# Moving the collection of y, the centring and the skip to TensorE and ScalarE, and two products to VectorE

## The edit

VectorE's three additions into y (`add_y`), its subtraction of the mean (`tail_centre`) and its skip (`add_skip`) are gone. TensorE begins the accumulation in y_ps with a matmul by the identity of what y has so far (or by diag(Ds) of the input, in the first direction), takes the centring as one matmul by the matrix `centre` in the place of the mean's matmul, and adds the skip with one more matmul; ScalarE copies the three results out of PSUM. VectorE takes `silu` and `tail_norm` from GpSimd. The constant row in `prep_delta` is a matmul of 3 rows of bf16 in the place of 128 rows of fp32.

```diff
@@ TensorE @@
                     pe.wait_ge(p_s, done(PAIRS, T.t(off), 2 * k + 1))
                     if k == 0:
                         pe.wait_ge(yev, done(1, T.t(off - 1)))
+                        passing(pe, "pe")
+                        if T.q(off) == 0:
+                            pe.matmul(Y, Ds_d[:], inputs(T, off), start=True, stop=False)
+                        else:
+                            past, y = gathered(T, off)
+                            pe.matmul(y, ident[:], past, start=True, stop=False)
                     for g in range(NG):
                         mm = pe.matmul(y_ps[g * DG:(g + 1) * DG, 0:CH], sum_n[:],
                                        prod[:, (2 * k + g // 2) % 4, g % 2, :],
-                                       start=(k == 0), stop=(k == NK - 1), tile_position=(0, g * DG))
+                                       start=False, stop=(k == NK - 1), tile_position=(0, g * DG))
...
-                    pe.matmul(S, neg_log[:], ones[:, 0:1].to_broadcast([P, CH]), start=True, stop=False)
+                    pe.matmul(S, neg_log[:], ones_b[:], start=True, stop=False)
...
-                    pe.matmul(M, ones_di[:], ya[:, bass.ds(c * CH, CH)], start=True, stop=True)\
+                    pe.matmul(M, centre[:], ya[:, bass.ds(c * CH, CH)], start=True, stop=True)\
...
-                    pe.matmul(m_ps[0:DM, 0:CH], w_out[:], yg[:], start=True, stop=True).then_inc(l_out, 1)
+                    skip = xs[:, slot, :].rearrange("p (h w) -> p h w", w=WP)[:, :, 1:1 + W]
+                    pe.matmul(m_ps[0:DM, 0:CH], skip_d[:], skip, start=True, stop=False)
+                    pe.matmul(m_ps[0:DM, 0:CH], w_out[:], yg[:], start=False, stop=True).then_inc(l_out, 1)
@@ ScalarE @@
+                def add_y(T, off):
+
+                    act.wait_ge(y_mm, done(NK, T.t(off), NK - 1))
+                    if T.q(off) == 0:
+                        act.wait_ge(l_yc, done(1, T.u * NC + T.chunk(off)))
+                    passing(act, "act")
+                    to, y = gathered(T, off)
+                    act.copy(to, y).then_inc(yev, 1)
+
+                def tail_centre(v, c):
+                    act.wait_ge(l_mean, done(1, v))
+                    passing(act, "act")
+                    act.copy(yc[:, bass.ds(c * CH, CH)], M).then_inc(l_yc, 1)
+
+                def add_skip(v, slot):
+                    act.wait_ge(l_out, done(1, v))
+                    act.wait_ge(b_store, 16 * v)
+                    act.copy(bo[:, slot, :], m_ps[0:DM, 0:CH]).then_inc(l_bo, 1)
...
                     decay(T, 0, 4)
+                    add_y(T, -1)
                     prep_delta(T, 2)
                     decay(T, 0, 5)
                     carry(T, 1)
...
                     decay(T, 0, 7)
                     carry(T, 2)
+                    if T.i == 0:
+                        tail_centre(v, T.c)
                     if T.i == 1:
                         tail_rs(v)
+                    if T.i == 3:
+                        add_skip(v, T.par())
                     decay(T, 1, 0)
@@ GpSimd @@
-                    if T.i == 1:
-                        tail_norm(v, T.c)
                     product(T, 7)
-                    if T.i == 2:
-                        silu(v + NC, T.c)
@@ VectorE @@
                     scan(T, 0)
                     scan_input(T, 0, 1)
                     scan(T, 1)
-                    add_y(T, -1)
+                    if T.i == 2 and T.c > 0 or T.i == 3 and T.c == 0:
+                        silu(T.u * NC + NC + (T.n - 2 * NC - 1), (T.n - 1) % NC)
                     scan(T, 2)
                     scan_input(T, 0, 2)
                     scan(T, 3)
                     scan(T, 4)
                     prep_du(T, 2)
                     scan(T, 5)
-                    if T.i == 0:
-                        tail_centre(v, T.c)
                     scan(T, 6)
-                    if T.i == 3:
-                        add_skip(v, T.par())
                     scan_input(T, 1, 0)
+                    if T.i == 1:
+                        tail_norm(v, T.c)
                     scan(T, 7)
...
+                dve.tensor_scalar(centre[:], ident[:], 1.0 / DI, None, ALU.subtract)
```

More of the change, by code:

```diff
@@ L228, in build @@
             zeroed = sem("zeroed")
+            split = sem("split")
             f_load = [sem("f_load0"), sem("f_load1")]
@@ L630, in build @@
             xc_pad = sb("xc_pad", [P, LP], scope=s)
-            xs = sb("xs", [DM, 2, 8 * WP], scope=s)
+            xs = sb("xs", [P, 2, 8 * WP], scope=s)
             xN = sb("xN", [P, L], scope=s)
@@ L655, in build @@
             neg_ident = sb("neg_ident", [P, P], scope=s)
-            neg_log = sb("neg_log", [P, P], scope=s)
+            log3 = sb("log3", [P, 4], scope=s)
+            log3b = sb("log3b", [P, 3], BF16, scope=s)
+            neg_log = sb("neg_log", [3, P], BF16, scope=s)
+            ones_b = sb("ones_b", [3, CH], BF16, scope=s)
+            centre = sb("centre", [P, P], scope=s)
+            Ds_d = sb("Ds_d", [P, P], scope=s)
+            skip_d = sb("skip_d", [P, DM], scope=s)
             ex = s.enter_context(nc.psum_tensor("ex", [P, 2, 1024], F32))
@@ L708, in state, with gathered @@
                 return hb[:, k, 1:NG * TW + 1].rearrange("p (g c) -> p g c", c=TW)[:, :, 0:CH]
+            def gathered(T, off):
+                q, c = T.q(off), T.chunk(off)
+                p = natural(q, c)
+                if q in (0, 2):
+                    return ya[:, bass.ds(p * CH, CH)], Y
+                return (ya[:].rearrange("p (h w) -> p w h", w=W)[:, bass.ds(p * 8, 8), :],
+                        Y.rearrange("p (w h) -> p w h", h=H))
             @block.sync
@@ L718, in load_skip @@
                     sp.wait_ge(l_bo, done(1, v - 1))
-                    sp.dma_start(xs[:, slot, :], d["xn"][bass.ds(((u + (UNITS - 1)) % UNITS) * DM, DM),
+                    sp.dma_start(xs[0:DM, slot, :], d["xn"][bass.ds(((u + (UNITS - 1)) % UNITS) * DM, DM),
                                                         bass.ds((c * 8 + 1) * WP, 8 * WP)]).then_inc(k_load, 16)
@@ L869, in tail_var, with tail_out @@
                     pe.matmul(M, ones_di[:], ysq[:], start=True, stop=True).then_inc(l_var, 1)
-                def tail_out(v, T=None):
+                def tail_out(v, slot, T=None):
                     m_free(T)
+                    pe.wait_ge(k_load, 16 * v + 16)
                     pe.wait_ge(l_bo, done(1, v - 1))
                     pe.wait_ge(l_yg, done(1, v))
-                    pe.matmul(m_ps[0:DM, 0:CH], w_out[:], yg[:], start=True, stop=True).then_inc(l_out, 1)
+                    skip = xs[:, slot, :].rearrange("p (h w) -> p h w", w=WP)[:, :, 1:1 + W]
+                    pe.matmul(m_ps[0:DM, 0:CH], skip_d[:], skip, start=True, stop=False)
+                    pe.matmul(m_ps[0:DM, 0:CH], w_out[:], yg[:], start=False, stop=True).then_inc(l_out, 1)
                 def m_read(T):
@@ L924, in body @@
                     if T.i == 3:
-                        tail_out(v, T)
+                        tail_out(v, T.par(), T)
                     sum_states(T, 0, 1)
@@ L930, in _ @@
                 pe.wait_ge(zeroed, 3)
+                pe.wait_ge(split, 10)
                 with pe.Fori(0, NC) as c:
@@ L966, in _ @@
                 pe.wait_ge(l_ln, done(1, UNITS * NC + (NC - 1)))
-                with pe.Fori(0, NC) as c:
-                    tail_out(c + UNITS * NC)
+                for c in range(NC):
+                    tail_out(UNITS * NC + c, c % 2)
             @block.scalar
@@ L1132, in _ @@
                 turns(act, body)
+                add_y(Turn(UNITS, 0, 0), -1)
+                with act.Fori(0, NC) as c:
+                    tail_centre(c + UNITS * NC, c)
                 with act.Fori(0, NC) as c:
@@ L1135, in _ @@
                     tail_rs(c + UNITS * NC)
-                with act.Fori(0, NC) as c:
-                    tail_affine(c + UNITS * NC, c)
+                for c in range(NC):
+                    tail_affine(UNITS * NC + c, c)
+                    add_skip(UNITS * NC + c, c % 2)
             @block.gpsimd
@@ L1162, in scan_input @@
                         .then_inc(dp_s, 1)
[L1164 to L1174, removed]
                 def body(T):
@@ L1187, in body @@
                     product(T, 6)
-                    if T.i == 1:
-                        tail_norm(v, T.c)
                     product(T, 7)
-                    if T.i == 2:
-                        silu(v + NC, T.c)
-                with pool.Fori(0, NC) as c:
-                    silu(c, c)
-                pool.wait_ge(x_s, done(1, NC - 1))
                 turns(pool, body)
-                with pool.Fori(0, NC) as c:
-                    tail_norm(c + UNITS * NC, c)
             @block.vector
@@ L1233, in prep_du, with silu, tail_norm @@
                     dve.tensor_tensor(st[:, 1, :], S, inputs(T, off), ALU.mult).then_inc(dt_u, 1)
-                def add_y(T, off):
```

(42 more changed lines are left out.)

## The program it belongs to

```
x = silu(depthwise_conv(x @ in_W) + conv_b)           # 128 channels
xs = [x, x transposed, x reversed, x transposed reversed]
delta = softplus(dt_W @ dts + dt_b);  B, C = x_proj_W @ xs
h = h * exp(delta * A) + (delta * u) * B              # 16 states per channel
y_k = sum_n(h * C) + xs_k * Ds_k
y = y_0 + reverse(y_2) + transpose(y_1 + reverse(y_3))
out = layernorm(y) @ out_W + skip_scale * x_branch
```

## Baseline

| what | value |
|---|---|
| time, median of 3 runs | 26127.91 us (26124.65 to 26133.35) |
| the profiled execution: its time, and its span | 26118.37 us, 26116.3 us |
| busy over the span: PE, DVE, ACT, POOL | 86%, 84%, 60%, 76% |
| the scan stage at 10000 to 11000 us, 44 rounds: DVE, POOL, PE, ACT busy | 963.35, 968.69, 833.38, 705.83 us |
| GpSimd's tail norm (L1174) in that stretch, mean of one | 1127 ns |
| ScalarE's copy of 128x448 from PSUM (L1029) in that stretch, mean of one | 528 ns |
| ScalarE's copy of 128x448 with a transposed read (L1077), mean of one | 1029 ns |
| from start to start of two fp32 matmuls of 128x448, clock granted in full / in half | 0.75 / 1.50 us |

### Its profile

How to read it: one execution, slowest core, us unless ns; L and a number is a source line. 1 busy time by engine, 2 the same in 40 slices (tenths; PEclk the granted TensorE clock), 3 DMA queues, 4 the chain that set the end, 5 groups by cost and what they waited for, 6 DMA issues and landing times. The chain is left out here.

```text
span 26116.3 us, 310023 instructions
## 1 busy us (share of the span) xinstructions
PE 22349.2 (86%) x68436; PEld 7812.9 (30%) x68436; DVE 21933.1 (84%) x14719; ACT 15581.3 (60%) x30555; POOL 19839.2 (76%) x10550
## 2 busy tenths in 40 slices
PE   9999999978888888888888888888888888888888
PEld 4444444422222222222222222222222222222223
DVE  4444444479999999999999999999999999999994
ACT  2222222266666666666666666666666666666665
POOL 0000000079999999999999999999999999999995
PEclk9999999988888888888888888888888888888888
DMA  0000000067777777777777777777777777777775
GB/s 17 15 15 15 15 15 15 15 132 151 150 150 150 151 152 150 151 151 151 150 150 150 151 151 150 150 150 150 151 150 150 150 151 151 150 151 150 151 150 136
DMA packets 2036558, 3202.18 MB, mean 123 GB/s; under 512 B 315096, under 2 KB 2025880, under 8 KB 2026016
## 3 DMA queue, kind: packets, MB, share of 16 engines
q1 hardware_dynamic: 2034720, 3182.87, 56.7%
HBM read 1402.39 MB, written 131.24 MB: 59 GB/s over the span
## 5 line engine op out<-in xcount | busy, mean ns | idle before, releaser
L1216 DVE TENSOR_TENSOR_SCAN hb<-ex,hb 128x898 f32<-128x898 f32 x7168 | 14263.9, 2013 | 356.8 <-ACT ex L981 356.7
L1147 POOL TENSOR_TENSOR prod<-hb,wb 128x896 f32<-128x896 f32 x7168 | 13694.9, 1928 | 790.7 <-DVE hb L1216 619.3
L981 ACT ACTIVATE ex<-wb,A 128x448 f32<-128x448 f32 x14340 | 8544.9, 629 | 4084.9 <-DVE hb L1216 4051.5
L1160 POOL TENSOR_TENSOR hb<-wb 128x896 f32<-128x896 f32 x2688 | 5611.1, 2087 | 0.0
L810 PE MATMUL y_ps<-prod,sum_n 128*32 128x448 f32 x28704 | 3791.0, 607 | 1611.5 <-POOL prod L1147 1610.5
L1226 DVE TENSOR_TENSOR hb<-wb,d_ps 128x1792 f32<-128x1792 f32 (+1 forms) x2689 | 4531.6, 1685 | 216.2 <-PE d_ps L801 216.2
L549 POOL TENSOR_TENSOR xh<-xc,rs 128x448 f32<-128x448 f32 x112 | 142.6, 1294 | 5109.3 <-ACT rs L502 5109.3
L801 PE MATMUL d_ps<-bcs,sel_b 32*128 32x448 f32 x5378 | 3234.2, 685 | 658.2 <-DVE hb L1226 656.9
L518 ACT ACTIVATE pex<-pp 112x448 f32<-112x448 f32 x1568 | 850.6, 542 | 3610.1 <-PE pp L386 3575.8
L586 DVE TENSOR_TENSOR acc<-acc,pex 112x448 f32<-112x448 f32 x1512 | 959.2, 634 | 2047.6 <-ACT pex L518 2037.6
L810 PEld LDWEIGHTS y_ps<-prod,sum_n 128*32 128x32 f32 x28704 | 600.1, 112 | 4096.7 <-POOL prod L1147 3214.6
(11 more groups left out here) (162 smaller groups left out, 23629.9 us busy)
## 6 DMA issues: line engine op xcount, KB each, us to landing
wb<-st SPq DMA_DIRECT2D x14368, 112.0 KB, 2.3
wb<-scratch_bc SPq DMA_DIRECT2D x3588, 336.0 KB, 6.1
scratch_bc<-bcs SPq DMA_DIRECT2D x898, 56.0 KB, 7.0
xc_pad<-scratch_xn SPq DMA_DIRECT2D x34, 841.0 KB, 10.4
xc_pad<-scratch_xn SPq DMA_DIRECT2D x34, 840.8 KB, 13.7
xg<-in_x SPq DMA_DIRECT2D x9, 3136.0 KB, 10.2
scratch_xn<-xnp SPq DMA_DIRECT2D x8, 3364.0 KB, 9.5
xs<-scratch_xn SPq DMA_DIRECT2D x231, 116.0 KB, 2.6
```

The source lines that it names most:

```text
L981: ins = act.activation(ex[:, s % 2, 512 * i + 63 * (1 - i):512 * i + 63 * (1 - i) + CH], wb[:, T.par(off), DL + g, :], ACT.Exp, scale=A[:, ...
L1147: pool.tensor_tensor(prod[:, s % 4, :, :], state(k)[:, g:g + 2, :], wb[:, T.par(), CN + k:CN + k + 1, :].to_broadcast([P, 2, CH]), ALU.mult)\
L1160: pool.tensor_tensor(state(k)[:, g:g + 2, :], wb[:, T.par(), DU + g:DU + g + 2, :], wb[:, T.par(), b:b + 1, :].to_broadcast([P, 2, CH]), A ...
L1216: dve.tensor_tensor_scan(o, a, o, 0.0, ALU.mult, ALU.add).then_inc(h_s, 1)
```

## Expected

VectorE and GpSimd were taken to bound the scan stage together. VectorE sheds 1003 us and gains 273, net 730; about 110 is taken back, so 26128 - 620 = 25,510 us, range 25,330 to 25,880.

## Timing with the edit

New time over old: 1.0089, so slower.

The changed kernel took 26347.19 us, median of 4 runs (26303.3 to 26388.13), against 26126.28 us before (4 runs, 26071.57 to 26133.35): a ratio of 1.0089, 95% interval 1.0067 to 1.0111. It is slower by about 220 us, where 616 us less were forecast. The profiled execution took 26362.88 us, with a span of 26361.1 us.

A forecast was written before the change was run, and what follows sets the result against it.

The forecast's parts named there:

- at about 610 ns, as its product of the same shape takes: On VectorE in the scan stage: the 448 multiplications taken from GpSimd cost about 610 ns each, 273 us in all.
- VectorE sheds 1003 us: On VectorE: 570 + 146 us of additions into y, 137 of centring and 150 of skip go away.
- the 730 forecast: On VectorE: net time shed, 1003 us lost less 273 us of multiplications gained, 730 us.
- the 110 that the forecast took back for TensorE: Scan stage: about 110 of 730 us lost to later release of GpSimd's product buffers and more waits for TensorE at half clock.
- VectorE and GpSimd bound the kernel together.: Scan stage, nearly four fifths of the time: both engines bound it, 97% and 96% busy, each passing states to the other.
- the 87% forecast: TensorE in the scan stage: the added matmuls, 0.2 to 0.4 us more a round, take it from 83% to 87% busy.
- 75%: ScalarE in the scan stage: some 1350 added copies, some 850 us, take it from 69% to about 75% busy.
- The strongest way to slower: Scan stage: TensorE becomes the bound, clock halved longer, each of 896 rounds 0.4 us longer, 26,490 us; slower overall 0.07.

## Afterwards

### Why the prediction was wrong

**The measured outcome and its main cause.** The change moves silu and the tail's norm, 448 products of 128x448 in the rounds, from GpSimd to VectorE. There they took 790 us and not 273, as they read both inputs from SBUF and were held up by GpSimd's instructions, which read SBUF too and fill 93% of the stage (8969 of 9600 us). In turn they delayed VectorE's scans and GpSimd's products. With the two products put back on GpSimd and all the rest of the change kept, the kernel took 25711.5 us against 26118.6 before: 407 us faster in the place of 220 slower. With them left on VectorE, but one of the two inputs read from PSUM, they took 599 and 617 ns, and the kernel 25514.3 us, 833 us under the changed one.

**The step that failed.** The prediction priced the moved products "at about 610 ns, as its product of the same shape takes". That product (x times delta) reads one input from PSUM; the moved ones read two from SBUF. Same operation, type and shape, different place of one operand. In the changed kernel silu took 1538 and the norm 1991 ns. Where GpSimd does nothing, before the first round and after the last, the same two products take 624 to 627 ns, so it is not two inputs in SBUF that are slow but GpSimd beside them. All 448 begin inside an instruction of GpSimd, and 440 of them end 0.48 to 0.49 us after it; GpSimd's next product lasts 2.30 to 2.33 us after a silu, against a median of 1.93. The Trainium skill, page "SBUF — State Buffer", section "SBUF: two separate sides", states this as an exclusive lock: whichever of a GpSimd operation and a VectorE operation with two SBUF inputs (against a GpSimd operation that reads SBUF) starts first has the shared port pair for the whole instruction, and the other fully blocks. The trace agrees in both ways round, with the lengths just given.

**The sum with that step put right.** VectorE sheds 1003 us and takes up 790, so about 210 us are left of the 730 forecast, and about 100 after the 110 that the forecast took back for TensorE: that would be some 26,025 us, still faster. The measured 26,347 lie about 320 us above. For this the prediction had no term: a blocked product also delays what stands behind it. The rounds with a norm or a silu in them became 1.07 and 1.80 us longer than before, the rounds without one 1.13 and 0.79 us shorter. One link of it shows in the trace. The norm stands in front of a round's last scan, and after 151 of the 224 norms GpSimd sat idle for 2.5 us until that scan's states came, 378 us in all; with one input of the norm read from PSUM it was 89 us. VectorE's waits for the inputs that TensorE spreads for its scans rose from 216 to 629 us, and GpSimd's for TensorE's sums of y, which free its product buffers, from 127 to 913. With the products on GpSimd again the latter fell to 183 us, with TensorE's list unchanged. How the rest of the delay becomes so much waiting was not traced instruction by instruction, and stays argued.

**"VectorE and GpSimd bound the kernel together."** This holds for the kernel before and for the rest of the change: with the two products alone moved to VectorE, that engine gained 542 us of work and the kernel 529 us, though GpSimd was relieved of 512; and with the products on GpSimd the gain ended at 407 us with GpSimd nearly full (10030.92 us busy of the 10200 from 15000 us on). In the changed kernel it no longer holds as stated. Both engines had more idle time than before, and when the additions into y were put back on VectorE, 720 us of work of which a shorter silu paid 191, the time stayed the same (26322.8 against 26347.2 us) and the waits shrank.

**The cost on TensorE and ScalarE.** The forecast took back 110 us of the gain for the identity matmul and the copies. With one factor of each moved product read from PSUM, so that they cost what was forecast, the time was 25,514 us against 25,510: the sum as a whole comes out. That the 110 us are right by themselves is not shown by it, as the term was not measured alone and its agreement to 4 us is in part luck. Without the matmul that begins the sum of y the changed kernel took 26286.8 us, a ratio to before of 1.0073 against 1.0089, with overlapping intervals; but the granted clock was lower then (0.83 against 0.87), and TensorE's busy time fell by 372 us and not by the matmul's 1217. TensorE is 84% busy in the first half of the scan stage, not the 87% forecast, and ScalarE 72%, not 75%.

**The strongest way to slower** was named as TensorE, with a halved clock for longer. The time did end on the slower side, but not by this way: the granted clock in the scan stage rose from 0.85 to 0.87.

### What to carry to other kernels

Before moving an elementwise operation to VectorE beside a GpSimd that is always busy, look at where each operand lies: two inputs in SBUF cost here 2.6 and 3.2 times what one in SBUF and one in PSUM cost (1538 against 599 ns, 1991 against 617). Price it by a row that has its operands in the same memories, not only the same shape. None of the VectorE instructions in the rounds of the kernel before had two such inputs (the rows name ex, d_ps, s_ps, y_ps or m_ps, all in PSUM, as one of them). Leave such a product on GpSimd (here the rest of the change then made the kernel 407 us faster than before, with GpSimd 98% busy), or have one factor come from PSUM: the 25,514 us here were measured with a factor that happened to lie there and not the right one, so that gain is a bound and not yet a kernel. And look at what stands behind the moved operation in its engine's list: here it was a scan for which GpSimd waited.

### What the runs showed of the hardware that was not expected

- The blocking works both ways, and its size depends on the phase. The same silu took 684 ns (the additions into y put back on VectorE, one of them in front of it), 825 ns (the products alone moved) and 1538 ns (the changed kernel); the norm took 1595 to 2020 ns. In the changed kernel the longest norm took 4676 ns.
- The granted clock did not fall as TensorE got more to do: in the first half of the scan stage it was 0.85 before, 0.87 with the change, 0.89 with the factor from PSUM, and 0.83 in the changed kernel with the matmul that begins the sum of y left out. No run here explains it.
- A matmul of 3 rows in bf16 was a single record of 442 ns, where the fp32 matmul of 128 rows that it replaced was two of 898 ns each (both in the scan stage).
